# Paged attention on one core: keys stored transposed per page, values gathered by row, page numbers clamped beforehand

### What does this kernel compute?

```python
q = rope(rmsnorm(x @ Wq.T)); k = rope(rmsnorm(x @ Wk.T)); v = x @ Wv.T
kc = k_cache[block_table].reshape(B, 512, 8, 128)   # 16 pages of 32 tokens for each batch
vc = v_cache[block_table].reshape(B, 512, 8, 128)
scores = einsum(q, concat(kc, k)) * D**-0.5, cached keys past cache_seqlens masked
o = softmax(scores) @ concat(vc, v)
x = x + quantised_product(o @ Wo.T)
```

### What was edited?

- Keys lie in DRAM transposed within a page (128 rows of 32 tokens, 128 B each), and 16 loads of 16 KB put them into `kraw` with the head dimension on the partitions. PE's four transposes of cached keys in each step are gone, and ACT and DVE read `kraw` in SBUF in place of PSUM.
- Values come by four indirect gathers of 128 rows of 512 B in each step, issued by POOL, with row numbers from a table that DVE computes in the first layer.
- The low part of the weights is made by DVE in place of POOL.
- DVE clamps the page numbers once in SBUF, and SP reads them without range checks. SP's key loads are one step ahead in place of two and stand ahead of the mask's load.

```diff
-def load_pages(nc, sp, t, shared, b, hk, kv, s_kv, first=0, n=NPP):
+def load_pages(nc, sp, t, shared, b, hk, kraw, s_k, first=0, n=NPP):
 
 
     _, pages = nc.values_load_multi_w_load_instructions(
-        shared.ids[0:1, bass.ds(b * NPP + first, n)], engines=[sp.engine], min_val=0, max_val=PAGES - 1)
+        shared.ids[0:1, bass.ds(b * NPP + first, n)], engines=[sp.engine], min_val=0, max_val=PAGES - 1,
+        skip_runtime_bounds_check_because="VectorE clamps the page numbers in SBUF before SP reads them")
 
     def load():
         for j, page in enumerate(pages, first):
-            sp.dma_start(kv[PSIZE * (j % PPT):PSIZE * (j % PPT + 1), j // PPT, :],
-                         t["kv"][bass.ds(hk, 1), bass.ds(page, 1)].rearrange("a b t n -> (a b t) n")
-                         ).then_inc(s_kv, 16)
+            sp.dma_start(kraw[:, PSIZE * j:PSIZE * (j + 1)],
+                         t["k_pages"][bass.ds(hk, 1), bass.ds(page, 1)].rearrange("a b d n -> (a b d) n")
+                         ).then_inc(s_k, 16)
 
     return load
+
+
+def gather_values(nc, t, rows, vraw, s_v):
+
+
+    for c in range(CT):
+        nc.gpsimd.indirect_dma_start(vraw[:, c, :], None, t["v_rows"],
+                                     bass.IndirectOffsetOnAxis(rows[:, c:c + 1], 0)).then_inc(s_v, 16)
...
                 if st.fixed and st.value == 0:
-                    sp.wait_ge(s_ids, 16)
+                    sp.wait_ge(s_ids, 17)
                 if st.has(0, B):
 
                     u, quarter = divmod(st.value, B // 2) if st.fixed else (1, p)
-                    load_pages(nc, sp, t, shared, u, 0, shared.kv[u], shared.s_kv[u], NPP // 4 * quarter, NPP // 4)()
+                    load_pages(nc, sp, t, shared, u, 0, shared.kraw[u], shared.s_k[u], NPP // 4 * quarter, NPP // 4)()
...
+                if st.fixed and 2 <= st.value < 4:
+
+                    if st.value == 2:
+                        pool.wait_ge(s_rows_out, 1)
+                    nc.gpsimd.tensor_copy(shared.rows[p][:, :], shared.row_table[:, p * CT:(p + 1) * CT]).then_inc(s_rows_out, 1)
+                    pool.wait_ge(s_rows_out, st.value)
+                    gather_values(nc, t, shared.rows[p], shared.vraw[p], shared.s_v[p])
...
+            dve.wait_ge(s_ids, 16)
+            page_ids = shared.ids[0:1, 0:B * NPP]
+            nc.vector.tensor_scalar(page_ids, page_ids, 0, PAGES - 1, ALU.max, ALU.min).then_inc(s_ids, 1)
...
+                if st.fixed and st.value == 1:
+                    dve.wait_ge(s_pages, 16)
+                    chain(nc.vector.tensor_copy(row_f[:, :], page_i[:, :]))
+                    chain(nc.vector.tensor_scalar(quarter[:, :], tok[:, :], float(PSIZE), None, ALU.is_ge))
+                    for g in range(2, PPT):
+                        chain(nc.vector.scalar_tensor_tensor(out=quarter[:, :], in0=tok[:, :], scalar=float(g * PSIZE), in1=quarter[:, :],
+                                                             op0=ALU.is_ge, op1=ALU.add))
+                    chain(nc.vector.tensor_scalar(row_f[:, :], row_f[:, :], quarter[:, :], float(PSIZE), ALU.subtract, ALU.mult))
+                    chain(nc.vector.tensor_scalar(row_f[:, :], row_f[:, :], tok[:, :], None, ALU.add))
+                    for hk in range(HK):
+                        last = nc.vector.tensor_scalar(shared.row_table[:, hk * B * CT:(hk + 1) * B * CT], row_f[:, :],
+                                                       float(hk * PAGES * PSIZE), None, ALU.add)
+                    last.then_inc(s_rows_out, 1)
...
-                if st.has(1, CHUNKS - AHEAD):
-
-                    chunk = st.number(lambda v: v + 1 + AHEAD)
-                    sp.wait_ge(ev["w_lo_out"], st.past(-1))
-                    st.hold()
-                    sp.dma_start(raw[q][:, :], flat(t["weights"][bass.ds(chunk, 1)])).then_inc(s_raw[q], 16)
                 if st.has(0, STEPS) and st.has(2, STEPS):
                     sp.wait_ge(ev["q_parts"], st.past())
                     sp.wait_ge(ev["k_parts"], st.past())
                     st.hold()
                     sp.dma_start(rope[p][:, :], flat(rope_dram[bass.ds(b, 1)])).then_inc(s_rope[p], 16)
+                if st.has(1, CHUNKS - AHEAD):
+
+                    chunk = st.number(lambda v: v + 1 + AHEAD)
+                    sp.wait_ge(ev["w_lo_out"], st.past(-1))
+                    st.hold()
+                    sp.dma_start(raw[q][:, :], flat(t["weights"][bass.ds(chunk, 1)])).then_inc(s_raw[q], 16)
+                if st.has(-1, STEPS) and st.has(1, STEPS):
+                    b = st.number(lambda v: (v + 1) & (B - 1))
+                    hk = st.number(lambda v: (v + 1) >> 3 & (HK - 1))
+                    load = load_pages(nc, sp, t, shared, b, hk, kraw[q], s_k[q])
+                    sp.wait_ge(ev["kc_lo"], st.past(-1))
+                    st.hold()
+                    load()
                 if st.has(0, STEPS) and st.has(1, STEPS):
                     b = st.number(lambda v: (v + 1) & (B - 1))
                     sp.wait_ge(ev["mx3"], st.past(-1))
                     st.hold()
                     sp.dma_start(mask[q][:, :], flat(mask_dram[bass.ds(b, 1)]).partition_broadcast(128)).then_inc(s_mask[q], 16)
-                if st.has(0, STEPS) and st.has(2, STEPS):
-                    b = st.number(lambda v: (v + 2) & (B - 1))
-                    hk = st.number(lambda v: (v + 2) >> 3 & (HK - 1))
-                    load = load_pages(nc, sp, t, shared, b, hk, kv[p], s_kv[p])
-                    sp.wait_ge(ev["kc_put"], st.past())
-                    sp.wait_ge(ev["v_out"], st.past())
-                    st.hold()
-                    load()
...
-                    elif st.has(0, STEPS):
-                        pe.wait_ge(ev["kn_lo" if kt else "kc_lo"], st.past())
+                    elif kt and st.has(0, STEPS):
+                        pe.wait_ge(ev["kn_lo"], st.past())
...
-                if st.has(1, STEPS):
-                    pe.wait_ge(s_kv[st.parity(1)], st.loads(1, NPP))
-                    pe.wait_ge(ev["pt_lo_out4"], st.past(-1))
-                    for c in range(CT):
-                        last = nc.tensor.transpose(ring[0][:, c * 128:(c + 1) * 128], kv[i1][:, c, 0:D], ident[:, :])
-                    last.then_inc(ev["kc_put"], 1)
...
-                    act.wait_ge(ev["kc_put"], st.past())
-                    nc.scalar.copy(kt_hi[:, 0:L], ring[0][:, :]).then_inc(ev["kc_hi"], 1)
+                    act.wait_ge(s_k[st.parity()], st.loads(0, NPP))
+                    act.wait_ge(ev["s_put3"], st.past(-1))
+                    nc.scalar.copy(kt_hi[:, 0:L], kraw[i0][:, :]).then_inc(ev["kc_hi"], 1)
...
-                if st.has(0, CHUNKS - AHEAD):
-                    pool.wait_ge(ev["w_hi_out"], st.past())
-                    at = st.number(lambda v: ((v + AHEAD) >> 3 & 1) * WCOLS + ((v + AHEAD) & (B - 1)) * WC)
-                    nc.gpsimd.tensor_tensor(w_lo[:, bass.ds(at, WC)], raw[i0][:, :],
-                                            w_hi[:, bass.ds(at, WC)].bitcast(F32), ALU.subtract).then_inc(ev["w_lo_out"], 1)
-                elif st.fixed and 0 <= st.value < STEPS:
-                    pool.sem_inc(ev["w_lo_out"], 1)
+                if st.has(0, STEPS) and st.has(2, STEPS):
+
+                    at = st.number(lambda v: (v + 2) * CT)
+                    nc.gpsimd.tensor_copy(rows[i0][:, :], row_table[:, bass.ds(at, CT)]).then_inc(ev["rows_out"], 1)
+                    pool.wait_ge(ev["rows_out"], st.past())
+                    pool.wait_ge(ev["v_out"], st.past())
+                    st.hold()
+                    gather_values(nc, t, rows[i0], vraw[i0], s_v[i0])
...
-                    pool.wait_ge(s_kv[st.parity(1)], st.loads(1, NPP))
+                    pool.wait_ge(s_v[st.parity(1)], st.loads(1, CT))
                     pool.wait_ge(ev["pv4"], st.past(-1))
                     pool.wait_ge(ev["vn_out"], st.past(1))
                     st.hold()
-                    nc.gpsimd.tensor_copy(v_hi[i1][:, 0:CT, :], kv[i1][:, :, D:2 * D])
+                    nc.gpsimd.tensor_copy(v_hi[i1][:, 0:CT, :], vraw[i1][:, :, :])
...
-                    nc.vector.tensor_tensor(kt_lo[:, 0:L], ring[0][:, :], kt_hi[:, 0:L].bitcast(F32), ALU.subtract).then_inc(ev["kc_lo"], 1)
+                    nc.vector.tensor_tensor(kt_lo[:, 0:L], kraw[i0][:, :], kt_hi[:, 0:L].bitcast(F32), ALU.subtract).then_inc(ev["kc_lo"], 1)
...
+                if st.has(0, CHUNKS - AHEAD):
+                    dve.wait_ge(ev["w_hi_out"], st.past())
+                    at = st.number(lambda v: ((v + AHEAD) >> 3 & 1) * WCOLS + ((v + AHEAD) & (B - 1)) * WC)
+                    nc.vector.tensor_tensor(w_lo[:, bass.ds(at, WC)], raw[i0][:, :],
+                                            w_hi[:, bass.ds(at, WC)].bitcast(F32), ALU.subtract).then_inc(ev["w_lo_out"], 1)
+                elif st.fixed and 0 <= st.value < STEPS:
+                    dve.sem_inc(ev["w_lo_out"], 1)
...
```

(54 more changed lines are left out.)

### What does the profiler show before the change?

How to read it: one execution, slowest core, us unless ns; L and a number is a source line. 1 busy time by engine, 2 the same in 40 slices (tenths; PEclk the granted TensorE clock), 3 DMA queues, 4 the chain that set the end, 5 groups by cost and what they waited for, 6 DMA issues and landing times.

```text
span 1271.4 us, 32257 instructions
## 1 busy us (share of the span) xinstructions
PE 1225.2 (96%) x7192; PEld 1058.8 (83%) x7192; DVE 863.7 (68%) x2134; ACT 740.4 (58%) x2002; POOL 729.4 (57%) x863
## 2 busy tenths in 40 slices
PE   5987999999999999999999999999999999999987
PEld 3666888888888888888888888888888888888765
DVE  5454766676776667777666777666667766676656
ACT  3323666666666666666666666666666666666522
POOL 3565666555556655555665555666555566555425
PEclk9997999999999999999999999999999999999999
DMA  7875333333333333333332333333333333333102
GB/s 263 281 267 190 121 118 120 124 97 105 119 119 119 123 108 97 117 119 119 121 120 94 111 119 119 119 124 104 99 119 119 119 122 112 96 116 119 35 17 100
DMA packets 97434, 156.57 MB, mean 123 GB/s; under 512 B 21881, under 2 KB 54778, under 8 KB 96386
## 3 DMA queue, kind: packets, MB, share of 16 engines
q1 hardware_dynamic: 97122, 156.12, 37.2%
q10 hardware_dynamic: 288, 0.19, 0.0%
HBM read 145.71 MB, written 10.51 MB: 123 GB/s over the span
## 4 chain that ended last, share of the span: by engine, by line
PE 88%; DVE 2%; issue 1%; ACT 1%; POOL 1%; DVEq 0%; ACTq 0%; POOLq 0%
PE slot L860 18%; PE ring L829 11%; PE slot L159 7%; PE slot L161 7%; PE slot L160 7%; PE o_bank L159 6%; PE o_bank L160 6%; PE o_bank L161 6%; PE wo_bank L159 5%; PE wo_bank L160 5%; PE wo_bank L161 5%; PE ring L903 2%; PE ring L911 2%; PE ring L787 1%; PE slot L942 1%
## 5 line engine op out<-in xcount | busy, mean ns | idle before, releaser
L1138 POOL TENSOR_SCALAR prob<-prob,rsum 128x640 f32<-128x640 f32 x256 | 200.3, 803 | 356.4 <-DVE rsum L1271 356.4
L991 ACT CAST pt_hi<-ring 128x512 fp32r<-128x512 f32 x320 | 187.7, 588 | 205.0 <-PE ring L829 205.0
L1186 DVE TENSOR_TENSOR pt_lo<-ring,pt_hi 128x512 fp32r<-128x512 f32 x320 | 220.3, 688 | 76.2 <-ACT pt_hi L991 70.4
L1048 ACT ACTIVATE prob<-score,nbias,rms 128x640 f32<-128x640 f32 x256 | 236.3, 923 | 25.3 <-DVE nbias L1265 25.1
L1261 DVE CUSTOM_DVE_ANT_0 score<-slot,mask 128x640 f32<-128x640 f32 x256 | 208.6, 815 | 2.9 <-PE slot L860 2.9
L829 PE MATMUL ring<-ident,prob 128*128 128x128 f32 x1280 | 191.1, 272 | 0.0
L829 PEld LDWEIGHTS ring<-ident,prob 128*128 128x128 f32 x1280 | 156.7, 140 | 35.1
L159 PE MATMUL slot<-w_hi,x1ts 128*128 (+1 forms) x512 | 179.6, 351 | 3.1 <-PEq L187 3.1
L161 PE MATMUL slot<-w_hi,x1ts 128*128 (+1 forms) x512 | 174.3, 340 | 0.0
L160 PE MATMUL slot<-w_lo,x1ts 128*128 (+1 forms) x512 | 173.1, 338 | 0.0
L1114 POOL TENSOR_TENSOR qk_rot<-qk_cos,qk_sin 128x640 f32<-128x640 f32 x64 | 99.9, 1562 | 85.3 <-DVE qk_sin L1229 85.3
(11 more groups left out here) (172 smaller groups left out, 2536.6 us busy)
## 6 DMA issues: line engine op xcount, KB each, us to landing
kv<-in_kv SPq DMA_DIRECT2D x1024, 32.0 KB, 1.6
x1ts<-x1t_scratch SPq DMA_DIRECT2D x64, 512.0 KB, 3.2
mask<-mask_scratch SPq DMA_DIRECT2D x64, 320.0 KB, 4.3
raw<-in_weights SPq DMA_DIRECT2D x63, 320.0 KB, 3.9
rope<-rope_scratch SPq DMA_DIRECT2D x64, 256.0 KB, 4.1
wc<-in_adapter_w SPq DMA_DIRECT2D x8, 1024.0 KB, 5.9
x1t_scratch<-x1t SPq DMA_DIRECT2D x8, 512.0 KB, 5.3
raw_a<-in_weights SPq DMA_DIRECT2D x9, 320.0 KB, 6.1
```

Source lines behind the costliest of these rows:

```text
L991: nc.scalar.copy(pt_hi[u][:, :], ring[kt % 2][:, :]).then_inc(ev[f"pt_hi_out{kt}"], 1)
L1048: nc.scalar.activation(prob[i0][:, h, :], score[h % 2][:, :], ACT.Exp, bias=nbias[:, h:h + 1], scale=rms[i0][:, h:h + 1], accum_out=psum_r ...
L1138: last = nc.gpsimd.tensor_scalar(prob[i0][:, h, :], prob[i0][:, h, :], rsum[:, h:h + 1], 1.0, ALU.mult, ALU.mult)
L1186: nc.vector.tensor_tensor(pt_lo[u][:, :], ring[kt % 2][:, :], pt_hi[u][:, :].bitcast(F32), ALU.subtract).then_inc(ev[f"pt_lo_out{kt}"], 1)
```

### How fast was the old version?

| | |
|---|---|
| median of three runs | 1274.28 us (1270.29 to 1276.54) |
| profiled execution, time / span | 1273.27 / 1271.4 us, mean granted clock 0.992 |
| busy PE / DVE / ACT / POOL | 96% / 68% / 58% / 57% |
| stretch 110 to 1180 us (attention) | PE busy 1065.49 of 1070.00 us, DMA share 0.35 |
| stretch 20 to 110 us (first layer) | PE busy 75.92 of 90.00 us, DMA share 0.77 |

### What was expected?

TensorE was taken to bound the attention, unless another engine or the transfers became slower than a step. Sum: 1274 - 28 (transposes) + 4 (first layer) = 1250 us, range 1238 to 1270.

### Faster or slower?

The kernel now needs 1.2% less time.

The changed kernel takes 1257.32 us (median of 4 runs, 1256.63 to 1259.48) against 1273.7 us before (4 runs, 1270.29 to 1276.54): a ratio of 0.9875, 95% interval 0.9848 to 0.9903. That is 16.4 us less, by the medians. The profiled execution took 1259.48 us with a span of 1257.3 us; the span before was 1271.4 us, so the two traces have 14.1 us to explain.

What follows compares the result with a forecast made beforehand.

Steps and rivals of the forecast that it cites:

- The direction: Whole kernel: faster by over 0.5% at 0.74, within 0.5% at 0.10, slower at 0.16.
- the main cause: Attention on TensorE: the four transposes of cached keys leave, 0.44 us in each of 64 steps, 28 us in all.
- What it hung on: SyncE's step: nearly full at about 17.3 us, falling without checks to about 15 us, below TensorE's 16.7 us.
- The first layer: First layer, DMA engines already 77% busy: 32 key pages in small packets cost time, 4 us allowed.
- the doubtful part: Transfers: whether the key pages' 131072 packets of 128 B fit on the DMA engines.
- VectorE's new work: Weights' low part on VectorE: about 0.8 us, half of GpSimd's 1.57 us, within 0.99 us idle ahead of the accumulation.
- The transfers: DMA engines: at 78 ns a packet, key pages add 50% of the 16 engines' span; 87% would still fit.
- The strongest way to slower: Small key packets or gathers over 2 us each on GpSimd set the step: 1338 us; slower had chance 0.16.

### Why was the prediction right, and where its sum was off?

The prediction was 1250 us, with 1238 to 1270 us as its range; the measured time is 1257.3 us. The direction and the main cause were right; 24 us were forecast and 16.4 us came. The two traces, which lie 14.1 us apart, show where the sum was off: 21.7 us less in the attention where 28 us were forecast, 6.0 us more ahead of it where 4 us were allowed, and 1.6 us more behind it.

**The main cause.** The kernel is faster because TensorE no longer transposes the cached keys. The engine works almost without a pause in the attention (1065.49 of 1070.00 us before), and the group of four transposes is 0.44 us long; a usual step went from 17.17 us to between 16.71 and 16.76 us. With four transposes put back alone, the changed kernel took 1280.5 us, 23.2 us more. Skipping the range checks alone, in the kernel before, brought 3.6 us, none of it in the attention by the trace.

**What it hung on.** The prediction called SyncE nearly full, about 17.3 us a step, and took it to fall to about 15 us without the checks, below TensorE's new step. The first half was right: the page loads came 17.24 us apart, slightly slower than TensorE's 17.17 us, and they cost no time, since they began 16 to 22 us ahead of TensorE's mark, the query transposes of their step. The second half was too cautious: the checks cost 4.1 us a step, and without them SyncE does about 13.2 us of work (16.74 us less about 3.5 us of waits). With the checks back in the changed kernel, SyncE's work alone was 17.42 us a step, TensorE waited for the key pages, and the time was 1291.0 us, worse than before the change. So in the changed kernel, whose key loads run one step ahead and no longer two, the transposes' 0.44 us could be collected only together with the unchecked reads, which by themselves brought 3.6 us. No run took the transposes alone from the kernel before, with its longer lead.

**The first layer, a term too small and with the wrong reason.** The prediction allowed 4 us, for key pages in small packets. The trace shows 6.0 us (119.9 us in place of 113.9 us to the first query transposes), and the reason is GpSimd: two groups of four gathers, some 5 us each, stand ahead of work that SyncE's loads and stores wait for. With these gathers replaced by plain loads of ScalarE, the first query transposes started at 111.7 us in place of 119.9 us, with the small packets still there. The 6.0 us are roughly what is left of these 8.2 us: in the kernel before, dropping the checks alone brought the first query transposes from 113.9 to 111.4 us, whereas behind the gathers it brought nothing (119.5 us with checks, 119.9 us without; one profile of each). The small packets were not the doubtful part.

**Terms that were missing.** In the attention the traces show 21.7 us less and not 28. Sixty-three intervals from one group of query transposes to the next, each 0.43 us shorter, would be 27 us. A few are not shorter: the second and third are 15.38 and 18.33 us, against 14.17 and 17.18 us before, and two later ones are 17.46 and 17.47 us. Together with the first, which did not shrink, that is about 5 us. In these four TensorE waited for GpSimd's normalised probabilities (4.2 us in all), which come after the gathers. In the two later ones GpSimd stood still for 2.08 us after one gather in place of 0.30 us, and with 0.88 us of slack that reached TensorE; why it stood still stays open. The tail is another 1.6 us longer, and its cause stays open too.

**VectorE's new work, mis-sized without harm.** The prediction took 0.8 us for the weights' low part and put it into an idle time of 0.99 us. It took 1.8 us on average, as in 58 of 63 cases an addition of GpSimd was already running (see the last section). Most of that idle time went (67.2 us in all before, 13.2 us after), and the rest was taken from pauses further on; TensorE's usual step shows no wait for it. That the time stayed hidden is read from the trace; no run moved this work back by itself.

**The transfers, with a price far too high.** The prediction priced each of the 131072 small key packets at 78 ns, the mean of all packets before, which come to 50% of the 16 engines' span, and 87% in all. It did not take off the 32768 packets of the loads that leave: the queue went from 97122 to 195570 packets, so by its own price 38% would have been added. And the price did not hold. In the trace of the changed kernel a packet of 128 B took 12.5 ns on average, and all of them 8.2% of the 16 engines' span; the page loads before, in packets of 1 KB at 55 ns, took 8.9%, and the gathers take another 4.6% now. The mean of 78 ns was made of packets from 4 B to 8 KB. The DMA engines' busy share in the attention rose from 0.35 to 0.43 only. That the transfers would fit was right, but their being the doubtful part was not.

**The strongest way to slower** was that packets or gathers set the step. A gather takes GpSimd 0.98 us on average, well under the 2 us named. But GpSimd has become the engine for which TensorE waits. The prediction saw room for 1.7 us a gather, 6.8 us in all, and in a usual step only 0.88 us is left: the four gathers take 4.8 us with the gaps between them, the row numbers 1.0 us with the wait for them, and the step itself is 0.4 us shorter. The engine that did stand ready to make the kernel slower was SyncE.

### What carries over to other kernels?

An engine that shows no waits may be the pacemaker, may just miss being it, or may be slower and live on a lead. The kernel before had two engines without waits, TensorE with 17.17 us and SyncE with 17.24 us in a step. Relieving SyncE alone was worth 3.6 us, and relieving TensorE with the checks left in, as the rest of this change stands, cost 17.5 us. Before shortening the first, price the second from its own timeline: without waits, its step is its work, and its lead, divided by what it loses in each step, says for how many steps that stays hidden. With the checks back in the changed kernel it lost 0.7 us a step and had some 10 us to lose, and the 18th step was the first long one.

A time won in the steady loop is easy to forecast from one step; what the new instructions cost at the start, where other chains run through the same engine, is a sum of its own.

### What did the runs show of the hardware?

The same subtraction over 128x640 (low part of the weights) took VectorE 0.81 to 0.90 us five times and 1.81 to 1.97 us the other 58 times. At the start of each of the 58, GpSimd's addition for `qk_rot` was already running; at none of the five was it. In the changed kernel, by tile (min/median/max ns), this subtraction and that of the cached keys:

```profile
L1269 DVE TENSOR_TENSOR w_lo<-raw,w_hi x63: 810/1815/1965, 125.7 to 1163.0; 128x640 f32 x60, 128x640 fp32r<-128x640 f32 x3
L1236 DVE TENSOR_TENSOR kt_lo<-kraw,kt_hi x64: 721/1041/1143, 122.8 to 1174.7; 128x512 fp32r<-128x512 f32 x64
```

And in its timeline, at a place where VectorE began before GpSimd:

```profile
125.90 2.06 POOL L1145 TENSOR_TENSOR qk_rot<-qk_cos,qk_sin 128x640 f32<-128x640 f32 x1 [1.69 <-DVE qk_sin L1261]
...
125.75 0.81 DVE L1269 TENSOR_TENSOR w_lo<-raw,w_hi 128x640 fp32r<-128x640 f32 x1
```

Here GpSimd's addition took 2.06 us in place of 1.56 us. At 643 us the order was the other way round: the addition began at 642.88 us and took its 1.56 us, and the subtraction begun at 643.31 us took 1.81 us. It still ran when GpSimd's next instruction, over 128x5, began at 644.53 us, and this one took 0.65 us, against 0.20 us before. The Trainium skill's page "SBUF — State Buffer", section "Who interferes with whom", says: "A DVE instruction with two SBUF inputs contends with a GpSimd instruction that reads SBUF". These rows agree, and in them whichever began later paid. The same holds for the split of the cached keys: with one input in PSUM it took 0.68 us, with both in SBUF 1.04 us (medians of 64), though 0.72 us at 134.43 us, where GpSimd had only a gather to issue. Work moved to VectorE from GpSimd is thus to be priced by what GpSimd does at that moment; half of GpSimd's 1.57 us was a guess that came true only where that addition had not begun.

A gather of 128 rows of 512 B by an indirect DMA kept GpSimd for 0.94 us (median of 256), and 0.30 us passed before the next one, with two exceptions of 2.08 us. Loading 16 KB as 128 packets of 128 B cost SyncE nearly the same to issue as 32 KB in 32 packets of 1 KB: 8.84 and 8.72 us for sixteen. In transit a packet of 128 B took 12.5 ns of a DMA engine on average, and one of 1 KB 55 ns.

A page number read with its range check cost SyncE about 0.26 us more than one without (4.1 us over sixteen).
